# Low halves written over the raw units: one pool of seven buffers instead of four raw ones and six low halves

## The edit

The four raw buffers become seven, in the same memory as the four and the six low halves had together. VectorE writes the low half over the raw half it has just read (the same bytes, seen as fp32r), so it no longer waits for a free place in a low ring, and the buffer is free for the next load when TensorE has finished with the low halves rather than when VectorE has made them. The `held` buffers of the sweep are treated in the same way. The static choice of a buffer takes the one used longest ago, and counts a unit with products as used six units later than it is. The order of loads, and all work of the engines, stay.

```diff
-RAW = 4
-HIGH, LOW = 6, 6
+RAW = 7
+HIGH = 6
+PRODUCT_LAG = 6
...
 def slots():
-    out, used = [], [-1] * (RAW + HELD)
+    out, used, held_by = [], [-1] * (RAW + HELD), [-1] * HELD
...
-            kept = [LOADS[u][4] == SUMS_ON["F"] and u == used[s] for s, u in enumerate(used) if s >= RAW and u >= 0]
-            spare = unit < SWEEP - VU and len(kept) == HELD
+            kept = [u >= 0 and LOADS[u][4] == SUMS_ON["F"] for u in held_by]
+            spare = unit < SWEEP - VU and min(held_by) >= 0
             free = list(range(RAW)) + [RAW + i for i in range(HELD) if spare and not kept[i]]
             out.append(min(free, key=lambda s: used[s]))
-        used[out[-1]] = unit
+        if out[-1] >= RAW:
+            held_by[out[-1] - RAW] = unit
+        used[out[-1]] = unit + (PRODUCT_LAG if products else 0)
...
-        raw = sb("raw", [P, RAW, JB * GC])
+        with nc.sbuf_tensor("raw", [P, RAW, JB * GC], F32) as raw:
+            pass
+        a_low = sb("a_low", [P, RAW, JB * GC], F32R)
         a_high = sb("a_high", [P, HIGH, GC], F32R)
-        a_low = sb("a_low", [P, LOW, GC], F32R)
...
+        def low_in(unit):
+
+            slot = SLOT[unit]
+            return a_low[:, slot, :] if slot < RAW else held_low[:, slot - RAW, :]
...
                     if LOADS[old][3]:
-                        sp.wait_ge(dve_half, JB * (SPLIT_NO[old] + 1))
+                        sp.wait_ge(pe_half, JB * (SPLIT_NO[old] + 1))
...
                         dve.wait_ge(act_half, h + 1)
-                        wait(dve, pe_half, h - LOW + 1)
-                        nc.vector.tensor_tensor(a_low[:, h % LOW, :], new[:, bass.ts(jb, GC)],
+                        nc.vector.tensor_tensor(low_in(unit)[:, bass.ts(jb, GC)], new[:, bass.ts(jb, GC)],
                                                 a_high[:, h % HIGH, :].bitcast(F32), ALU.subtract).then_inc(dve_half, 1)
...
                             last = nc.tensor.matmul(acc[:, r.bank, bass.ts(c, BANK)],
-                                                    h_high[LAYER[r.p] % 2][:, b, :], a_low[:, (JB * s + jb) % LOW, bass.ts(c, BANK)],
+                                                    h_high[LAYER[r.p] % 2][:, b, :], low_in(unit)[:, jb * GC + c * BANK:jb * GC + (c + 1) * BANK],
                                                     start=False, stop=unit == r.last and jb == JB - 1)
                     last.then_inc(pe_half, 1)
```

More of the change, by code:

```diff
@@ L330, in sem @@
             return ctx.enter_context(nc.semaphore(name))
-        raw = sb("raw", [P, RAW, JB * GC])
+        with nc.sbuf_tensor("raw", [P, RAW, JB * GC], F32) as raw:
+            pass
+        a_low = sb("a_low", [P, RAW, JB * GC], F32R)
         a_high = sb("a_high", [P, HIGH, GC], F32R)
-        a_low = sb("a_low", [P, LOW, GC], F32R)
         x = sb("x", [P, NB, F])
         with nc.sbuf_tensor("held", [P, HELD, JB * GC], F32) as held:
+            pass
+        with nc.sbuf_tensor("held_low", [P, HELD, JB * GC], F32R) as held_low:
             pass
@@ L1180, in low_by_chunk @@
                             last = nc.tensor.matmul(acc[:, r.bank, bass.ts(c, BANK)], h_high[LAYER[r.p] % 2][:, b, :],
-                                                    a_low[:, (JB * s + jb) % LOW, bass.ts(c, BANK)],
+                                                    low_in(unit)[:, jb * GC + c * BANK:jb * GC + (c + 1) * BANK],
                                                     start=False, stop=unit == r.last and jb == JB - 1)
@@ L1221, in low_by_half @@
                         for c in range(CH):
-                            last = nc.tensor.matmul(bank(row_bank(g) + c), ones_r[:, :], a_low[:, (JB * s + jb) % LOW, bass.ts(c, BANK)],
+                            last = nc.tensor.matmul(bank(row_bank(g) + c), ones_r[:, :], low_in(unit)[:, jb * GC + c * BANK:jb * GC + (c + 1) * BANK],
                                                     start=False, stop=last_of_row)
```

## The program it belongs to

```python
h = jnp.maximum(_layernorm(x, axis=-1), 0.0)
x = x + _L0_gnn_ref(h, adj, L0_gnn_W, L0_gnn_b)      # D^-1/2 (A+I) D^-1/2 h W^T + b
h = jnp.maximum(_layernorm(x, axis=-1), 0.0)
x = x + _L1_gnn_ref(h, adj, ...)                      # GRU cell on relu(A h W^T + b)
h = jnp.maximum(_layernorm(x, axis=-1), 0.0)
x = x + _L2_gnn_ref(h, adj, L2_gnn_W_in, L2_gnn_W_out)  # A/deg h W_in + A^T/deg h W_out
h = jnp.maximum(_layernorm(x, axis=-1), 0.0)
x = x + _L3_gnn_ref(L3_gnn_t, h, adj, ...)            # relu(mean over a*A+(1-a)I of h W^T + b)
```

## Baseline

| what | before |
|---|---|
| median of three runs | 1092.66 us |
| the profiled execution, its time | 1090.07 us |
| its span | 1088.3 us |
| TensorE (PE) busy | 1033.1 us, 95% |
| VectorE (DVE) busy | 866.0 us, 80% |
| ScalarE (ACT) busy | 737.1 us, 68% |
| chain that ended last: PE, DMA, ACT, DVE | 88%, 6%, 2%, 2% |
| DMA over the span | 337.25 MB, 310 GB/s |

### One profiled run, no edit

One profiled execution on the slowest core, in us unless ns is written; L12 is line 12 of the kernel. 1 busy time (PEld: TensorE's weight loads), 2 busy tenths in 40 slices (PEclk: granted clock), 3 DMA queues, 4 the chain that ended last, 5 costly groups with the idle time before them and its releaser, 6 DMA issues.

```text
span 1088.3 us, 13266 instructions
## 1 busy us (share of the span) xinstructions
PE 1033.1 (95%) x4624; PEld 836.8 (77%) x4624; DVE 866.0 (80%) x1125; ACT 737.1 (68%) x1059; POOL 55.5 (5%) x46
## 2 busy tenths in 40 slices
PE   1499999999999999999999999999999999999996
PEld 1378887788888777777777878888888888888885
DVE  5777888798666989745779889859866987699996
ACT  2788478764544874845567787858856986597773
POOL 0011112010000000000000000000000000000000
PEclk9999999999999999999999999999999999999999
DMA  9999999767575897744557899968997999699993
GB/s 382 422 421 419 421 417 380 296 232 270 196 263 198 321 339 267 257 161 162 199 222 280 323 386 333 376 241 321 374 360 270 349 372 379 240 347 371 350 341 133
DMA packets 47297, 337.25 MB, mean 310 GB/s; under 512 B 5376, under 2 KB 5632, under 8 KB 6784
## 3 DMA queue, kind: packets, MB, share of 16 engines
q1 hardware_dynamic: 47232, 336.42, 80.8%
HBM read 334.30 MB, written 2.10 MB: 309 GB/s over the span
## 4 chain that ended last, share of the span: by engine, by line
PE 88%; DMA 6%; ACT 2%; DVE 2%; issue 1%; SPq 0%; ACTq 0%; DVEq 0%
PE acc L1199 50%; PE acc L1228 25%; DMA raw<-a_rows 4%; PE E L1095 3%; PE E L1208 1%; PE E L1222 1%; DMA held<-a_rows 1%; PE E L1118 1%; PE E L1115 1%; PE acc L1158 1%; ACT a_high L734 1%; PE acc L1180 1%; DMA raw<-a_cols 1%; DVE a_low L1032 1%; PE E L1081 1%
## 5 line engine op out<-in xcount | busy, mean ns | idle before, releaser
L1032 DVE TENSOR_TENSOR a_low<-raw,a_high 128x1024 fp32r<-128x1024 f32 x530 | 617.4, 1219 | 131.0 <-PE acc L1228 74.7
L736 ACT CAST a_high<-raw 128x1024 fp32r<-128x1024 f32 x402 | 402.2, 1055 | 147.8 <-DMA raw<-a_rows 58.7
L1199 PE MATMUL acc<-a_high,h_high 128*128 128x512 f32 x1252 | 397.1, 398 | 22.9 <-DVE h_low L911 22.6
L1199 PE MATMUL acc<-a_high,h_low 128*128 128x512 f32 x1252 | 390.7, 393 | 0.0
L1228 PE MATMUL acc<-a_low,h_high 128*128 128x512 f32 x1240 | 333.8, 392 | 0.9 <-DVE a_low L1032 0.8
L1199 PEld LDWEIGHTS acc<-a_high,h_high 128*128 128x128 f32 x1252 | 232.5, 189 | 76.1 <-DVE h_low L911 23.2
L1228 PEld LDWEIGHTS acc<-a_low,h_high 128*128 128x128 f32 x1240 | 232.2, 189 | 51.6 <-DVE a_low L1032 2.6
L1199 PEld LDWEIGHTS acc<-a_high,h_low 128*128 128x128 f32 x1252 | 233.9, 189 | 49.3
L734 ACT ACTIVATE a_high<-raw 128x1024 fp32r<-128x1024 f32 x128 | 134.7, 1057 | 53.5 <-issue 34.4
L585 POOL TENSOR_TENSOR rstd<-veps,mhalf 128x8 f32<-128x8 f32 x12 | 27.2, 2265 | 749.7 <-DVE veps L763 749.7
L722 ACT ACTIVATE raw<-raw 128x1024 f32<-128x1024 f32 x38 | 39.9, 1053 | 26.8 <-DMA raw<-a_cols 26.8
(11 more groups left out here) (116 smaller groups left out, 556.4 us busy)
## 6 DMA issues: line engine op xcount, KB each, us to landing
raw<-a_rows SPq DMA_DIRECT2D x201, 1024.0 KB, 6.7
raw<-a_cols SPq DMA_DIRECT2D x91, 1024.0 KB, 5.9
held<-a_rows SPq DMA_DIRECT2D x15, 1024.0 KB, 12.2
held<-a_cols SPq DMA_DIRECT2D x9, 1024.0 KB, 16.3
x<-x_in SPq DMA_DIRECT2D x4, 512.0 KB, 14.4
out<-x SPq DMA_DIRECT2D x4, 512.0 KB, 5.6
par<-params SPq DMA_DIRECT2D x1, 707.5 KB, 13.8
brow<-rows SPq DMA_DIRECT2D x2, 64.0 KB, 11.5
```

The costliest lines, as they stand in the source:

```text
L736: nc.scalar.copy(target, source).then_inc(act_half, 1)
L1032: nc.vector.tensor_tensor(a_low[:, h % LOW, :], new[:, bass.ts(jb, GC)], a_high[:, h % HIGH, :].bitcast(F32), ALU.subtract).then_inc(dve_h ...
L1199: last = nc.tensor.matmul(acc[:, r.bank, bass.ts(c, BANK)], part[:, b, :], a_high[:, (JB * s + jb) % HIGH, bass.ts(c, BANK)], start=unit = ...
```

## A guess before measuring

TensorE was taken to bound the kernel from 200 us to the last epilogue, so only its idling for want of a unit could be won: 1092.7 - 1.2 - 0.6 = 1090.9 us, range 1086.8 to 1094.0 with 8 chances in 10.

## On the chip

Change in run time: -0.33%.

The median fell from 1092.66 us to 1088.72 us (1087.97 to 1089.71), a ratio of 0.9967 with a 95% interval of 0.9952 to 0.9981: 3.9 us, with 2.1 to 5.2 us inside the interval. The traced execution after took 1088.32 us with a span of 1086.5 us; the traced one of before took 1090.07 us, less than any of the five timed beside the change (1092.05 to 1094.72 us), so these two traces show only 1.8 us of the gain. TensorE's work is the same (1033.3 us busy after, 1033.1 before), VectorE's too: the subtraction in place takes 1218 ns where the one into the ring took 1219.

A forecast was written before the change was run, and what follows sets the result against it.

The forecast's parts named there:

- largest term, 1.2 us at the end of the sweep: At the sweep's end, 180 to 195 us: a deeper load queue should win back about 1.2 us of TensorE's 2.0 us idle.
- second, 0.6 us at a stall in the passes: At 615 us, TensorE idles 1.9 us behind ScalarE: a deeper store of loaded units may win a third, 0.6 us.
- A gain of over 0.2%: Whole kernel: faster by over 0.2% had chance 0.41, within 0.2% 0.42, slower 0.17.
- The waits it removes lie off the path.: SyncE's 876.8 us waiting for VectorE's low halves and VectorE's 75.0 us for TensorE: slack of engines that run ahead.
- The depth from load to matmul is the same.: Behind the sweep: four raw and three low units become seven shared ones, same depth; only more of them can be loads.

## Looking back

### Why the prediction was right or wrong

The main cause is the number of loaded units that the passes can keep. With four raw buffers, each given back only when VectorE had split its unit, ScalarE waited 65.9 us for late loads between 210 us and the end; with seven buffers given back by TensorE none of its waits there is put down to a load. When nothing but the old limit on loads was put back in the passes, with the writing in place and all else as changed, the kernel took 1092.4 us, a ratio of 1.0001 to the kernel before: the whole gain of 3.9 us hangs on that limit.

Why four were too few can be read off durations. A load of rows takes 6.5 us to land, and its unit is then rounded and split in two halves (about 1.06 + 1.06 + 1.22 = 3.3 us), before the next load into the buffer can go: 9.8 us by this estimate. In the stages with one product TensorE takes 1.81 + 0.91 = 2.72 us for a unit, 10.9 us for four. About 1 us of slack is left, and the work of ScalarE in an epilogue (3.19 us for eight normalizations and 1.06 us for the high part, one behind the other at 604 us) is longer than that. Lost time comes back slowly, too: a unit of 1.05 MB in 2.72 us is 385 GB/s by this estimate, and the fullest 15 us read here had 419. Seven buffers have 7 x 2.72 = 19.0 us to go round, for a trip of about 4.9 + 3.3 + 2.7 = 10.9 us, as it now ends with TensorE. That the memory of the low ring lay unused while VectorE was behind is argued from this, not measured.

**The direction and the range were right.** The forecast was 1090.9 us with 1086.8 to 1094.0 as its range, faster by 1.8 us; measured were 1088.72 us, faster by 3.9 us. Its largest term, 1.2 us at the end of the sweep, failed, and its second, 0.6 us at a stall in the passes, was mis-sized. That the time fell into the range owes something to luck: a gain that isn't there stood in for part of one that was put too small. A gain of over 0.2% was given no more chance (0.41) than one within 0.2% (0.42).

**"The waits it removes lie off the path."** It held for VectorE: with its wait for the low ring put back alone in the changed kernel the time was 1088.27 us. It failed for SyncE. Its 876.8 us of waiting for VectorE's low halves were called slack of an engine that runs ahead, but that is the wait for a free buffer, and where ScalarE in turn waits for the load, it is part of a loop. The total isn't its price: SyncE still waits 782.8 us for TensorE after the change. The sign was in the trace before: from 210 us on, 60 waits of ScalarE at its commonest rounding line for loads of rows, 48.8 us, none over 2.6 us. Here these many short waits meant that the loop had little slack, even while TensorE was busy for 16.00 of 16 us from 600 to 616 us, ahead of its stall.

**"The depth from load to matmul is the same."** True as a sum (four and three, or seven) and misleading. Depth tied to one kind of content was worth less here than depth that can be either: around an epilogue of ScalarE, the loads were held up for want of a raw buffer (up to 5.7 us for one issue), whatever room the low ring had. At 600 to 616 us, around such an epilogue, the DMA engines worked 0.75 of the time before and 0.99 after.

**The sweep's end, 1.2 us of gain.** This step failed. A deeper queue of loads was to win back part of the 2.0 us that TensorE idles from 180 to 195 us. That idle time was no want of a unit: TensorE waited 2.48 us there for VectorE's `h_low`, which comes behind ScalarE's normalization of the last part of `x`, and it waits 2.48 us after the change too. The load landed 1.05 us earlier, but ScalarE began the normalization only 0.16 us earlier and TensorE went on 0.17 us earlier (195.32 against 195.49 us), and two traces of the kernel before differ by 0.38 us there. With the old limit on loads put back in the sweep alone the changed kernel took 1088.69 us: no part of the gain is made there.

**The stall at 615 to 630 us, 0.6 us of gain.** TensorE waits there (at 626 us) for ScalarE to copy a closed sum out of PSUM, and ScalarE is late because its loads were. A deeper store of loaded units was to win a third of the 1.9 us. The mechanism was right, the size too small: TensorE's idle time there fell by 1.5 us (from 13.13 to 14.61 of 15 us busy). And a second trace of the kernel before showed what the first didn't: behind that wait the granted clock fell, to 0.70 and 0.88 in two windows of 4 us, and the next three groups of matmuls took 1.6 us more than with the change, so that behind them TensorE was 3.25 us later than in the changed kernel. By the Trainium skill, TensorE: Matmul & The Clock Gate (Part 1: The HAM clock gate), the array runs at one of two rates, 1.2 or 2.4 GHz, by how busy it has been. The trace agrees: the four matmuls by the low halves took 1.71 us against 0.92. The same page of the Trainium skill (HAM oscillation — how this bites in real kernels) tells of matmuls that are slow behind waits for loads. Three traces with the old limit on loads and the copy in its place show the wait; in two of them slow matmuls follow, 1.6 us each, and in the third, the first trace of the kernel before, the clock stayed at 1.00.

**What the prediction had no place for** is that the loss isn't tied to the one stall. With the copy at 626 us moved one unit earlier in ScalarE's order and the old buffers kept, that stall was gone and one execution had a span of 1086.8 us, level with the change; the median was still 1091.73 us (1091.12 us for the kernel before beside it), and two further traces showed TensorE waiting 1.0 and 0.8 us at 657 us instead, behind other late loads. Mending the visible stall bought nothing in the median; the store of loads did. It also brought the executions closer together: the five of the changed kernel lie within 1.7 us, the twelve with the old limit on loads put back in the passes within 4.3 us.

Open: only the traced executions show where their time went. That the late loads cost 3.9 us in the median is shown by the limit put back; how this splits into waits and slow matmuls over the untraced executions isn't, and neither is whether the wait at 657 us would come without the moved copy.

### What to carry to other kernels

Compare the round trip of a buffer (load, each step up to its release) with the time in which the bounding engine uses up all buffers of that kind; if the margin is smaller than the longest other job of an engine in the loop, suspect that the buffers are too few, though the bounding engine shows full. Here the margin was about 1 us by the estimate above, and ScalarE's epilogue took 4.25 us. Two rings that pass a unit on can be one pool when the second form fits in place of the first: the same memory then holds whatever is short. A stall that one trace shows may stand for a class of them; test the class (put the limit back, lift it everywhere) before mending the one.

### What the runs showed of the hardware

TensorE idled about 2.3 us at the same place, from the closing of the sum to the next matmul, in the first trace of the kernel before and in the one of the changed kernel with the old limit on loads put back in the passes (626.10 to 628.41 us and 628.54 to 630.84 us). In the first the granted clock stayed at 1.00; in the second a window of 4 us behind it had 0.57, and the next three groups of matmuls took 1.6 us longer. So a wait of the same length cost 2.3 us in the one and 3.9 us in the other.

VectorE's subtraction wrote its fp32r result over its own float32 source at the price of the one into another buffer (1218 against 1219 ns for 1024 columns). And the time from issue to landing depended on when buffers came free: the median load of rows fell from 6.5 to 4.9 us in the passes, with the same bytes in the same order, and was 6.4 us with the old limit put back. That the loads are then issued more evenly may be the reason; no run tests it.
